# The first pieces of two weight matrices loaded chunk by chunk, each chunk with its own semaphore

**Profile.** One profiled execution on the slowest core, in us unless ns is written; L12 is line 12 of the kernel. 1 busy time (PEld: TensorE's weight loads), 2 busy tenths in 40 slices (PEclk: granted clock), 3 DMA queues, 4 the chain that ended last, 5 costly groups with the idle time before them and its releaser, 6 DMA issues.

```text
span 1159.1 us, 14298 instructions; the slowest of 8 cores (1155.2 to 1159.1 us)
## 1 busy us (share of the span) xinstructions
PE 1115.6 (96%) x5069; PEld 566.6 (49%) x5172; DVE 761.2 (66%) x540; ACT 444.5 (38%) x378; POOL 366.4 (32%) x388
## 2 busy tenths in 40 slices
PE   4679999999999999999999999999999999999998
PEld 1224444444555555555555555555555555555554
DVE  0003111118998999999898786887878787887811
ACT  0000000003346764746547363636354545445230
POOL 3101111112586722415324141414151423323131
PEclk9989999999999999999999999999999999999999
DMA  8999999999988859577585656555555647373100
GB/s 131 191 180 200 187 189 185 187 179 168 241 207 142 161 141 167 113 151 122 109 159 111 133 98 133 109 118 101 119 116 103 128 91 143 76 154 73 37 19 28
DMA packets 43270, 156.47 MB, mean 135 GB/s; under 512 B 5056, under 2 KB 5056, under 8 KB 35136
## 3 DMA queue, kind: packets, MB, share of 16 engines
q0 software_dynamic: 22176, 113.29, 58.6%
q1 hardware_dynamic: 21024, 42.26, 11.5%
HBM read 245.74 MB, written 16.78 MB: 226 GB/s over the span
## 4 chain that ended last, share of the span: by engine, by line
PE 76%; DMA 15%; issue 3%; POOL 2%; DVE 2%; ACT 1%; POOLq 0%; DVEq 0%; ACTq 0%
PE ps L255 30%; PE ps L251 30%; DMA w1r<-w_in 12%; PE ps L311 7%; PE ps L232 4%; PE ps L334 4%; DMA xi<-x_in 3%; PE ps L239 1%; DVE S L371 1%; ACT w1r L544 1%; PE ps L296 0%; POOL yb L737 0%; POOL yb L734 0%; POOL w1r L682 0%; POOL aux L745 0%
## 5 line engine op out<-in xcount | busy, mean ns | idle before, releaser
L371 DVE TENSOR_REDUCE S<-w1r 128x128 f32<-128x4096 f32 (+1 forms) x80 | 352.4, 4412 | 12.2 <-ACT w1r L544 12.0
L251 PE MATMUL ps<-Ab,w2T 128*128 128x512 bf16 x855 | 324.2, 379 | 1.4
L255 PE MATMUL ps<-WmT,w2T 128*128 128x512 bf16 x838 | 317.7, 379 | 0.5
L311 PE MATMUL ps<-w2T,w1r 128*128 128x512 bf16 x815 | 181.2, 381 | 8.8 <-DMA w1r<-w_in 7.6
L544 ACT ACTIVATE w1r<-xi 128x4096 f32<-128x4096 bf16 x16 | 58.0, 3625 | 311.2 <-DMA xi<-x_in 261.9
L357 DVE TENSOR_TENSOR Ab<-ps,aux 128x512 bf16<-128x512 f32 x32 | 20.0, 683 | 224.4 <-PE ps L311 220.8
L544 ACT ACTIVATE w1r<-w2T 128x4096 f32<-128x4096 bf16 x32 | 116.0, 3624 | 98.3 <-DVE S L371 98.3
L255 PE MATMUL ps<-WmT,w1r 128*128 128x512 bf16 x384 | 145.6, 379 | 0.8
L255 PE MATMUL ps<-WmT,xi 128*128 128x512 bf16 x378 | 143.3, 379 | 0.5
L737 POOL TENSOR_TENSOR yb<-yb,tb 128x512 f32<-128x512 f32 x64 | 81.6, 1275 | 195.4 <-ACT tb L576 194.2
L251 PE MATMUL ps<-Ab,xi 128*128 128x512 bf16 x375 | 142.2, 379 | 0.3
(11 more groups left out here) (86 smaller groups left out, 1060.1 us busy)
## 6 DMA issues: line engine op xcount, KB each, us to landing
w1r<-w_in POOLq DMA_DIRECT2D x64, 512.0 KB, 23.1
w2T<-x_in POOLq DMA_DIRECT2D x32, 1024.0 KB, 11.1
w1r<-x_in POOLq DMA_DIRECT2D x16, 1024.0 KB, 10.9
aux<-xres_in SPq DMA_DIRECT2D x64, 256.0 KB, 3.1
out_t<-aux SPq DMA_DIRECT2D x64, 256.0 KB, 5.4
xi<-x_in POOLq DMA_DIRECT2D x15, 1024.0 KB, 10.9
aux<-sm_in SPq DMA_DIRECT2D x16, 512.0 KB, 13.1
w2T<-w_in POOLq DMA_DIRECT2D x8, 512.0 KB, 33.7
```

The source lines that it names most:

```text
L251: m = t.matmul(unit_bank(y_unit(i))[:, :], xc(i, c), Ab32[:, c, :], start=(c == 0), stop=(c == SC - 1))
L255: m = t.matmul(unit_bank(f_unit(i))[:, :], xc(i, c), WmT32[:, c, :], start=(c == 0), stop=(c == SC - 1))
L311: i = t.matmul(ps[(b % 2) * 4 + j][:, :], w1s[:, n % 8, dd, j * 128:(j + 1) * 128], w2T32[:, d, :], start=(d == 0), stop=(d == SC - 1))
L371: v.tensor_reduce(dst, src.rearrange("p (h k l) -> p k h l", h=8, l=4), AX.XY, ALU.add).then_inc(read, 1)
```

**Timings so far.**

| what | value |
|---|---|
| TensorE busy (matmul) | 1115.6 us, 96% of the span |
| VectorE, ScalarE, GpSimd busy | 761.2, 444.5, 366.4 us |
| TensorE waiting at L296 for `w1r<-w_in` | 25.1 us, 8 times |
| TensorE waiting at L311 for `w1r<-w_in` | 7.6 us, 4 times |
| loads `w1r<-w_in` | 64 of 512.0 KB, median 23.1 us from issue to landing |
| loads `w2T<-w_in` | 8 of 512.0 KB, median 33.7 us from issue to landing |

**Reference program.**

```python
attn = einsum('ds,td->st', w1, w2) * sparse_mask      # 4096 x 4096
xn   = layernorm(x)                                   # x: 2 x 4096 x 4096, f32
y    = gelu(einsum('bds,st->bdt', xn, attn) + b2)     # exact gelu
f    = einsum('bsh,oh->bso', xn, W * mask)
out  = x + y + f
```

**Change tried.** The loads of w2 piece 0 and of w1 pieces (0, 0) and (1, 0) are each cut in four, one for every chunk `d`, and issued in the order w2, block 0, block 1 for each chunk. Each of the twelve loads has a semaphore of its own, and the matmuls of chunk `d` wait for those of their chunk. The later pieces are loaded whole, as before; the counts that the slots 0 and 1 of the ring are waited for are adapted.

```diff
+        w2_one = [sem(f"w2_one{i}") for i in range(4)]
+        w1_one = [sem(f"w1_one{i}") for i in range(8)]
...
                     for b in (0, 1):
                         n = piece_no[b, q]
-                        t.wait_ge(w1_ld[n % 8], 16 * (n // 8 + 1))
-                        t.wait_ge(w2_ld[q], 16)
+                        if q == 0:
+                            t.wait_ge(w1_one[2 * dd + b], 16)
+                            t.wait_ge(w2_one[dd], 16)
+                        else:
+                            t.wait_ge(w1_ld[n % 8], 16 * (n // 8 + (n % 8 > 1)))
+                            t.wait_ge(w2_ld[q], 16)
...
-                    t.wait_ge(w1_ld[n % 8], 16 * (n // 8 + 1))
-                    t.wait_ge(w2_ld[q], 16)
+                    t.wait_ge(w1_ld[n % 8], 16 * (n // 8 + (n % 8 > 1)))
+                    if q > 0:
+                        t.wait_ge(w2_ld[q], 16)
...
-            for q in range(8):
+            for d in range(4):
+                g_.dma_start(out=w2T32[:, d, :], in_=w2_in[0, :, d * 512:(d + 1) * 512]
+                             ).then_inc(w2_one[d], 16)
+                for b in (0, 1):
+                    g_.dma_start(out=w1s[:, b, d, :], in_=w1_in[b, 0, :, d * 512:(d + 1) * 512]
+                                 ).then_inc(w1_one[2 * d + b], 16)
+            for q in range(1, 8):
                 g_.dma_start(out=w2T[:, q * 2048:(q + 1) * 2048],
                              in_=w2_in[q, :, :]).then_inc(w2_ld[q], 16)
                 w1_load(2 * q)
```

**Predicted.** Loads on full DMA queues, not TensorE, were taken to set the pace where the change acts. The early start gave 0 us and the smaller packets +0.4 us, so 1159.5 us, no change, range 1155.5 to 1163.0 us.

**Effect.** Run time went up by 1.4%.

The kernel after takes 1175.62 us (median of 3 runs, 1174.34 to 1176.5), against 1159.29 us before: a ratio of 1.0141, 95% interval [1.0121, 1.0162]. It is 16.33 us slower.

What follows compares the result with a forecast made beforehand.

Steps and rivals of the forecast that it cites:

- the loads set the pace: Where the change acts, loads, not TensorE, bound the kernel: DMA share full from about 13 us, TensorE waiting until 227.09 us.
- 0 us on the path for the early start: First matmul near 6 us, 7 us earlier, becomes longer waits before 84.44 us; 0 us on the path setting the end.
- the same 3 MB go first in the same queue, and pieces 2 onwards land when they did: First loads: cutting them leaves later pieces' arrival unchanged, so the 7 us won become waits before 84.44 us.
- the price of a packet: First loads: 384 packets become 1536; at 0.101 us each the chunks take 9.7 us against 9.3 us, +0.4 us.
- The named way to slower: First loads: a converting packet of 2 KB read takes 0.15 us, adding 4.7 us: 1164 us; chance of slower 0.21.
- a full DMA share: DMA engines: 1.02 to 1.05 of 16 busy from about 13 us, still full at 190 to 215 us, so loads set the pace.

**Why the prediction was wrong.**

The main cause: the chunks' rows of 2 KB lie 8 KB apart in memory, and at that stride the first 3 MB load slowly. With the change, twelve loads each read a quarter of every 8 KB row; the cores then wrote 75 to 92 GB/s from 3 to 17 us, against 131 to 145 before, and the kernel took 1175.62 us instead of 1159.29. With the rows padded to 10 KB (in tensors of their own) and all else of the change kept, the cores wrote 128 to 133 GB/s and the kernel took 1161.84 us, a ratio of 1.0011 [0.9999, 1.0023] to the kernel before, while the change itself on that chip stood at 1.0133 [1.0115, 1.0151]. With each chunk laid in one stretch of memory, in the same tensors, the cores wrote 128 to 134 GB/s, and their last wait for a load ahead of the long run of matmuls ended at 84.1 to 85.5 us, nearly as before the change (82.5 to 84.6).

- **Right: the loads set the pace, and an earlier first matmul is worth nothing.** The prediction put 0 us on the path for the early start. With padded rows the first matmul moved from 13.39 to 7.07 us on the slowest cores, and the wait that ends before the long run of matmuls moved from 84.44 to 86.53 us, not forward. The time won at the front became waits behind it.

- **Wrong: "the same 3 MB go first in the same queue, and pieces 2 onwards land when they did".** The bytes were the same, the rate was not. On the slowest core the last of the first 3 MB came at 34.72 us instead of 15.87, and that last wait ended 17.5 us later (100.00 against 82.48 us on this core). Between the slowest cores of the two profiles it is 15.56 us, of 15.9 us between their spans. From that wait on TensorE runs 178.71 us without a pause, so that nothing of the delay can be made up.

- **The step that failed is the price of a packet.** The prediction took 0.101 us for a packet of 2 KB from another queue and got +0.4 us for the chunks (its rows give 9.4 us, not 9.3, for the whole rows, so +0.3; that decides nothing). The packets of that queue convert nothing, a good part of them are stores of the result (16.78 of 42.26 MB), and they move other data at other times. On the slowest core the first queue's packets took 0.857 x 14 us x 16 engines / 1164 = 0.165 us each from 3 to 17 us (85.7% of the engines' time, 1164 packets); on the eight cores it was 0.144 to 0.175 us. With padded rows the same reckoning gives 0.127 to 0.129 us: part of the error is the small converting packet itself, the larger part on most cores the stride. Small packets as such cost little: with three whole loads made of packets of 2 KB the kernel took 1160.43 us (ratio 1.0003 [0.9971, 1.0035]). The number of loads costs nothing that shows: with twelve loads of 32 partitions and whole rows all cores wrote 130 to 138 GB/s in that stretch, and their last waits ended at 82.6 to 85.1 us.

- **The named way to slower was the right kind and too small.** It had 0.15 us for a packet, 4.7 us in all and 1164 us. The price was close to the 0.165 us that came; the sum was not. With 0.165 us it would have been some 6 us, where the slowest core lost 15.6, because it let all cores, and all pieces of a queue, share the delay evenly. They do not. From 17 to 31 us the core that was through with most of its small packets wrote 198 GB/s, its neighbour 134; the sum, 332, was that of before (168 + 168 = 336). The kernel's time is that of the core left behind: in the profile after, the last wait of four cores ended 4.5 to 8.3 us later than on the same cores before, that of the other four 15.0 to 17.5 us later. Within the slowest core the order of the bytes counts too. Of its 17.5 us, an estimate from the bytes its first queue had written puts 10.5 us down to missing bytes (12.45 MB were there at 82.48 us before, and only at 93 us after); in the remaining 7 us parts of later pieces came before the piece waited for was whole (13.66 MB written at 100.00 us). Why the queue brings the pieces so unevenly was not tested.

- **From a full DMA share the prediction concluded that the bytes keep coming at their rate.** The share is the time that packets take, not what they bring. On the late core it was 1.00 from 17 to 31 us at 134 GB/s, and 1.03 before at 168.

On the sharing: the Trainium skill, in "HBM Reference", section "Specifications (TRN2)", gives one memory of about 716 GB/s to two cores. The trace agrees as far as it goes: 336 GB/s written by two neighbours are 672 GB/s read, since the loads turn f32 into bf16, and after the change one gained what the other lost. On the size: the Trainium skill, in "DMA: Bandwidth & Descriptors", section "Specifications", names 512 B as the smallest transfer for full rate. Packets of 2 KB from padded rows and from chunks laid in one stretch agree (125 to 139 GB/s written, near the 131 to 145 of whole rows); rows 8 KB apart do not (75 to 92, and 76 to 98 when the change was run again).

Open: what in the memory the stride of 8 KB collides with. That the rows of one load then fall on a part of it only fits the cure by padding, and the smaller loss with each piece loaded in two halves, 4 KB of every 8 KB row at a time (1162.78 us, ratio 1.0027 [1.0016, 1.0038]), but no run looks inside the memory. Only one other stride was tried, and with it the pieces lay in other tensors; that it is the power of two that matters is not shown. The kernel with the chunks in one stretch, where the tensors stayed, ran on another chip than the repeat of the change.

**What to carry to other kernels.**

Before a load is cut, look at what the pieces read: a quarter of every 8 KB row is another pattern than the whole row, and here it cost 1.4%, where the same cut with the rows padded to 10 KB cost nothing in kernel time that could be told from noise (1.0011 [0.9999, 1.0023]), and with the chunks in one stretch the early loads ran nearly as before. Take the price of a packet from rows with the same pattern in memory, and read throughput, not busy share, to see whether a queue runs at its pace. And where the loads set the pace, starting the compute earlier only moves its waits: with padded rows the first matmul came 6 us earlier and nothing was won.

**What the runs showed of the hardware that was not expected.**

- Neighbouring cores do not share evenly when one has small packets left: 198 against 134 GB/s from 17 to 31 us, and 197 against 133 when the change was run again, at nearly the sum of before (336). Spans that had lain within 3.9 us (1155.2 to 1159.1 us before) came to lie 14.3 us apart.
- Which cores fall behind is not fixed. With the pieces loaded in two halves, 4 KB of every 8 KB row at a time, the four odd cores were late in the profiled execution (last wait 87.7 to 88.3 us) and the four even ones not (83.8 to 85.0); in another execution of the same kernel cores 0 and 2 took 1160.6 and 1159.9 us, cores 1 and 3 only 1158.2 and 1156.8.
- Where the start is early and broken, TensorE's matmuls are slow: on the late core it computed 4 or 8 of them between waits, at a granted clock of 0.50 (1.2 GHz, the lower of its two levels) from 17 to 45 us, 7.46 us for 16 of them against 13.18 us for 58 before. Two other late cores, 3 and 4, took the same 7.46 us for 16, although their rows read 1.00; why the recorded clock differs there is open. It is not what made cores late: with padded rows the slowest core had 0.63 from 17 to 31 us, and the kernel's time could not be told from that of before.
